# Second layer of a four-layer tower: its recurrent attention split anew between the stage that inverts and the stage that solves

### Which function is being tuned?

```python
q, k, v, w = (x @ Wq.T), (x @ Wk.T), (x @ Wv.T), (x @ Ww.T)     # each split in 8 heads of 32
beta = sigmoid(x @ Wbeta.T + bbeta) * 2.0
g = log_sigmoid(x @ Wg.T + bg)
w = w / (norm(w) + 1e-6)
def step(S, (q_t, k_t, v_t, w_t, beta_t, g_t)):
    S = S - beta_t * outer(S @ w_t, w_t)
    S = S + outer(k_t, v_t)
    res = exp(g_t) * (q_t * 32 ** -0.5) @ S
    return S, res
out = scan(step, ...) @ Wo.T
h = h + out
```

### What was edited?

`householder_attention` now calls five functions. The projections keep k and v, and w and q, of all sequences; the copies of x transposed are no longer kept. The squares and their sums are made sequence by sequence beside the projections, and the scaling of w and q beside the products of the diagonal blocks. The work that doesn't need the inverse (transposing q, k and v, the two score matrices, their masks, and their application to k and v) moves from the last stage into the stage of the inversion: TensorE and ScalarE, with GpSimd for the masks. Score matrices are made by 32-row products of each head on its own rows in place of 128-row products with spread operands, and values come out transposed, head by head, in 32-column products. The last stage keeps the block solve and what depends on it; right sides are summed by VectorE and solutions copied by ScalarE, for all heads. The hardware loops over sequences are written out.

```diff
     with Space(nc) as s:
...
+        wt = s.sb("a1_wt", [T, B, 4, T])
...
+            layer_norm_block(nc, "a1_ln", K.h, xn, beside=first_loads)
+            householder_projections(nc, K, xn, wkv, wwq, wbg, bbg, loads, kv, wq, bg, ss)
+        diagonal_products(nc, K, wq, bg, ss, wt, diag_dram)
+        invert_and_attend_ahead(nc, K, kv, wq, wt, diag_dram, inv_dram)
+        solve_and_attend(nc, K, wo, kv, wq, wt, inv_dram)
     end_of_layer(nc)
+def householder_projections(nc, K, xn, wkv, wwq, wbg, bbg, loads, kv, wq, bg, ss):
...
+                for b in range(B):
+                    if b + 1 < B:
+                        transpose_in(b + 1)
...
+                    nc.tensor.matmul(p_kv[b % 2][:], xt[:, b % 2], wkv[:], start=True, stop=True).then_inc(kv_ps, 1)
...
+                    nc.tensor.matmul(p_wq[b % 2][:], xt[:, b % 2], wwq[:], start=True, stop=True)
+                    nc.tensor.matmul(p_t[b % 2][:, G], xt[:, b % 2], wbg[:], start=True, stop=True).then_inc(w_ps, 1)
+def diagonal_products(nc, K, wq, bg, ss, wt, diag_dram):
...
+            @block.gpsimd
...
+                    g.tensor_tensor(out=heads(bw[:, b % 2]), in0=heads(wq[:, b, 0]), in1=each(bg[:, b, 0:NH]),
+                                    op=ALU.mult).then_inc(bw_ready, 1)
...
+                for b in range(B):
+                    if b + 2 < B:
+                        normal(b + 2)
+                    gated(b)
                     negate(b)
...
+def invert_and_attend_ahead(nc, K, kv, wq, wt, diag_dram, inv_dram):
...
+                def masked(m, triangle):
+                    flat = m.rearrange("s r j t -> s (r j) t")
+                    return g.tensor_tensor(out=flat, in0=flat, in1=per_tile(triangle, NH), op=ALU.mult)
+
+                for b in range(B):
+                    g.wait_ge(copied, 2 * b + 1)
+                    masked(bm[:, b % 2], K.before[:]).then_inc(b_ready, 1)
+                    g.wait_ge(copied, 2 * b + 2)
+                    masked(am[:, b % 2], K.up_to[:]).then_inc(a_ready, 1)
...
+                turned(0)
+                for b in range(B):
+                    unmasked(b)
+                    if b + 1 < B:
+                        turned(b + 1)
+                    if b:
+                        applied(b - 1)
+                applied(B - 1)
...
+                def products(b):
...
+                    for r in range(2):
+                        for j in range(PER):
+                            d = slice(DH * j, DH * j + DH)
+                            nc.tensor.matmul(p_s[:, j, r * T:(r + 1) * T], kvt[d, b % 2, 2 + r], wt[d, b, 2 + r],
+                                             start=True, stop=True)
...
+                def apply(b):
+                    pe.wait_ge(b_ready, b + 1)
...
+                                nc.tensor.matmul(p_r[b % 2][t, 0, h], bm[:, b % 2, r, j, t], kv[:, b, 0, h], start=True,
+                                                 stop=True)
+                    pe.wait_ge(a_ready, b + 1)
...
+                            last = nc.tensor.matmul(p_r[b % 2][DH * j:DH * j + DH, 1, r * T:(r + 1) * T], kv[:, b, 1, h],
+                                                    am[:, b % 2, r, j], start=True, stop=True)
...
+                for b in range(B):
+                    if b + 1 < B:
+                        products(b + 1)
+                    if b + 2 < B:
+                        transposes(b + 2)
+                    apply(b)
+def solve_and_attend(nc, K, wo, kv, wq, wt, inv_dram):
...
+                def right_side(b, c, r):
+                    v.wait_ge(e_ps[r], (NC - 1) * b + c)
+                    nc.vector.tensor_tensor(rr[block_of(c), r], p_c[block_of(c), r, 0], kv[block_of(c), b, 0, r * T:(r + 1) * T],
+                                            ALU.add).then_inc(rr_ready[r], 1)
...
+                def solved(b, c):
                     for r in range(2):
+                        act.wait_ge(x_ps[r], NC * b + c + 1)
+                        nc.scalar.activation(uu[block_of(c), b % 2, r], p_c[block_of(c), r, 1], ACT.Copy
+                                             ).then_inc(uu_ready[r], 1)
...
+                low(0)
+                for b in range(B + 2):
+                    if b < B:
+                        solve(b, 0)
+                    if 0 <= b - 1 < B:
+                        turn(b - 1)
+                    if 0 <= b - 2:
+                        project(b - 2)
+                    if b < B:
+                        earlier(b, 1)
+                        solve(b, 1)
+                    if 0 <= b - 1 < B:
+                        queries(b - 1)
+                    if b < B:
+                        earlier(b, 2)
+                        solve(b, 2)
+                        earlier(b, 3)
+                        if b + 1 < B:
+                            low(b + 1)
+                        solve(b, 3)
+                    if 0 <= b - 1 < B:
+                        values(b - 1)
```

More of the change, by code:

```diff
@@ L1263, in householder_attention @@
[L1263 to L1342, removed]
@@ new lines, in diagonal_products, with heads, each, _ @@
+def diagonal_products(nc, K, wq, bg, ss, wt, diag_dram):
+    NH, DH, PER, CK = 8, 32, 4, 32
+    NC = T // CK
+    with Space(nc) as s:
+        rw = s.sb("a1d_rw", [T, B, NH])
+        bw = s.sb("a1d_bw", [T, 2, NH * DH])
+        neg = s.sb("a1d_neg", [T, B, NH, CK])
+        p_t = [s.ps(f"a1d_p_t{u}", [T, 4, T]) for u in range(2)]
+        p_d = s.ps("a1d_p_d", [T, PER, 512])
+        pd = p_d[:, :, 0:2 * CK].rearrange("t j (g i) -> t j g i", g=2)
+        norm_ready, exp_ready, bg_ready, w_ready, bw_ready, t_ps, wt_ready, d_ps, neg_ready, stored, own = (
+            s.sem("a1d_" + n) for n in ("norm_ready", "exp_ready", "bg_ready", "w_ready", "bw_ready", "t_ps", "wt_ready",
+                                        "d_ps", "neg_ready", "stored", "own"))
+        def heads(a):
+            return a.rearrange("t (h d) -> t h d", d=DH)
+        def each(column):
+            return column.unsqueeze(2).to_broadcast([T, NH, DH])
+        with nc.Block() as block:
+            @block.gpsimd
+            def _(g):
+                g.wait_ge(bg_ready, 1)
+                for b in range(B):
+                    g.wait_ge(w_ready, b + 1)
+                    if b >= 2:
+                        g.wait_ge(t_ps, b - 1)
+                    g.tensor_tensor(out=heads(bw[:, b % 2]), in0=heads(wq[:, b, 0]), in1=each(bg[:, b, 0:NH]),
+                                    op=ALU.mult).then_inc(bw_ready, 1)
@@ L1351, in _ @@
                 nc.scalar.activation(bg[:], bg[:], ACT.Exp, scale=-1.0).then_inc(exp_ready, 1)
+                for b in range(B):
+                    act.wait_ge(t_ps, b + 1)
+                    nc.scalar.activation(wt[:, b], p_t[b % 2][:], ACT.Copy).then_inc(wt_ready, 1)
             @block.vector
             def _(v):
[L1355 to L1364, removed]
@@ L1408, in negate @@
                                             ALU.mult).then_inc(neg_ready, 1)
-                v.sem_inc(t_ps, 2)
-                for p in range(2):
-                    tokens(p, p)
-                with v.Fori(0, B // 2 - 1) as i:
-                    for p in range(2):
-                        tokens(2 * i + p + 2, p)
-                        negate(2 * i + p)
-                for b in (B - 2, B - 1):
-                    negate(b)
-            @block.scalar
-            def _(act):
-                with act.Fori(0, B // 2) as i:
-                    for p in range(2):
-                        b = 2 * i + p
-                        act.wait_ge(t_ps, b + 3)
-                        act.wait_ge(neg_ready, b + 1)
-                        nc.scalar.activation(wts[:, p], p_t[p][:], ACT.Copy).then_inc(wts_ready, 1)
-                        nc.scalar.activation(wt[:, b], p_t[p][:], ACT.Copy).then_inc(kept, 1)
+                chain = Own(v, own)
@@ new lines, in _ @@
+                v.wait_ge(norm_ready, 1)
+                chain.done(nc.vector.tensor_scalar(rw[:], rw[:], 1e-6, None, ALU.add))
+                chain.done(nc.vector.reciprocal(rw[:].rearrange("t b h -> t (b h)"), rw[:].rearrange("t b h -> t (b h)")))
+                for b in range(2):
+                    normal(b)
+                v.wait_ge(exp_ready, 1)
+                chain.done(nc.vector.tensor_scalar(bg[:], bg[:], 1.0, None, ALU.add))
+                chain.done(nc.vector.reciprocal(bg[:].rearrange("t b h -> t (b h)"), bg[:].rearrange("t b h -> t (b h)")))
@@ L1430, in _, with transposes @@
+                nc.vector.tensor_scalar(bg[:, :, 0:NH], bg[:, :, 0:NH], 2.0, None, ALU.mult).then_inc(bg_ready, 1)
+                chain.done(nc.vector.tensor_scalar(bg[:, :, NH:2 * NH], bg[:, :, NH:2 * NH], DH ** -0.5, None, ALU.mult))
+                for b in range(B):
+                    if b + 2 < B:
+                        normal(b + 2)
+                    gated(b)
+                    negate(b)
             @block.tensor
             def _(pe):
-                def transposes(n, p):
```

(223 more changed lines are left out.)

469 lines of the change are left out of this document (174 added, 295 removed).

### Where does the old version spend its time?

One profiled execution on the slowest core, in us unless ns is written; L12 is line 12 of the kernel. 1 busy time (PEld: TensorE's weight loads), 2 busy tenths in 40 slices (PEclk: granted clock), 3 DMA queues, 4 the chain that ended last, 5 costly groups with the idle time before them and its releaser, 6 DMA issues. The chain is left out here.

```text
span 1794.3 us, 29825 instructions
## 1 busy us (share of the span) xinstructions
PE 1024.0 (57%) x8740; PEld 766.9 (43%) x8741; DVE 902.3 (50%) x3104; ACT 460.9 (26%) x1518; POOL 591.4 (33%) x725
## 2 busy tenths in 40 slices
PE   0496739165009999999707223343650399997221
PEld 0264639144006777677605123233550267775111
DVE  3666254354983333333383345535549857775222
ACT  0222315143002222222203101112120078885000
POOL 3231113312004223332007440252001077774774
PEclk9997959687559999999558655566765589998555
DMA  5000012104010000000223121127405044443111
GB/s 159 0 0 1 1 31 58 50 0 94 0 47 10 10 6 6 6 6 6 72 94 90 50 53 52 31 65 229 118 25 96 14 114 133 133 134 91 49 48 58
DMA packets 142752, 100.27 MB, mean 56 GB/s; under 512 B 48976, under 2 KB 129744, under 8 KB 142288
## 3 DMA queue, kind: packets, MB, share of 16 engines
q1 hardware_dynamic: 126544, 66.34, 13.7%
q0 software_dynamic: 16128, 32.99, 6.6%
HBM read 73.08 MB, written 26.21 MB: 55 GB/s over the span
## 5 line engine op out<-in xcount | busy, mean ns | idle before, releaser
L2722 POOL DMA_INDIRECT L_ffn_x_xg<-L_ffn_xn_dram,L_ffn_who x160 | 151.3, 946 | 99.7 <-POOLq L2554 51.2
L1109 POOL DMA_INDIRECT L_ffn_c_og<-L_ffn_o_dram,L_ffn_c_at x160 | 151.8, 949 | 63.9 <-issue 38.6
L2745 PE MATMUL L_ffn_x_p_h<-L_ffn_wgu,L_ffn_x_xgt 128*128 x320 | 101.9, 442 | 0.0
L2849 DVE SCALAR_TENSOR_TENSOR L_ffn_x_hid<-L_ffn_x_sg,L_ffn_x_gate,L_ffn_x_p_h 128x128 f32<-128x128 f32 x160 | 55.5, 347 | 54.1 <-ACT L_ffn_x_sg L2802 52.8
L1138 DVE TENSOR_TENSOR h<-h,L_ffn_c_og 128x128 f32 x96 | 28.2, 294 | 92.3 <-DMA L_ffn_c_og<-L_ffn_o_dram,L_ffn_c_at 92.3
L1721 PE MATMUL a1s_p_q<-a_xt,a_wq 128*128 (+1 forms) x64 | 13.4, 292 | 103.8 <-PEq L1488 103.2
L991 POOL DMA_INDIRECT L_ffn_x_xg<-L_ffn_xn_dram,L_ffn_who x48 | 46.1, 960 | 58.7 <-issue 31.0
L1134 DVE SCALAR_TENSOR_TENSOR h<-L_ffn_c_og,L_ffn_gate,h 128x128 f32 x64 | 22.5, 352 | 82.3 <-DMA L_ffn_c_og<-L_ffn_o_dram,L_ffn_c_at 82.3
L1585 POOL COPY a1s_k<-a_kv 128x128 f32 (+1 forms) x32 | 9.3, 290 | 164.7 <-ACT a1s_qkv L1672 164.6
L2745 PEld LDWEIGHTS L_ffn_x_p_h<-L_ffn_wgu,L_ffn_x_xgt 128*128 128x128 f32 x320 | 55.6, 194 | 13.4 <-issue 0.8
L2797 ACT ACTIVATE L_ffn_x_xgt<-L_ffn_x_p_t 128x128 f32<-128x128 f32 x160 | 31.9, 293 | 94.4 <-PE L_ffn_x_p_t L2738 94.4
(11 more groups left out here) (532 smaller groups left out, 3070.8 us busy)
## 6 DMA issues: line engine op xcount, KB each, us to landing
L_ffn_o_dram<-L_ffn_x_ob SPq DMA_DIRECT2D x104, 128.0 KB, 1.8
L_ffn_wgu<-in_L_ffn_Wg SPq DMA_DIRECT2D x1, 5120.0 KB, 16.7
L_ffn_wgu<-in_L_ffn_Wu SPq DMA_DIRECT2D x1, 5120.0 KB, 31.8
L_ffn_xn_dram<-L_ffn_xn SPq DMA_DIRECT2D x4, 1024.0 KB, 5.5
L_ffn_wd<-in_L_ffn_Wd SPq DMA_DIRECT2D x4, 1024.0 KB, 13.5
L_ffn_x_xg<-L_ffn_xn_dram,L_ffn_who POOLq DMA_INDIRECT x248, 2.7
L_ffn_w2a<-in_L_ffn_W SPq DMA_DIRECT2D x5, 512.0 KB, 11.0
L_ffn_c_og<-L_ffn_o_dram,L_ffn_c_at POOLq DMA_INDIRECT x160, 2.5
```

The lines of the kernel that those rows point to most:

```text
L1109: g.indirect_dma_start(out=og[:, u, r, :], out_offset=None, in_=o_dram, in_offset=bass.IndirectOffsetOnAxis(ap=at[:, u, r:r + 1], axis=0)) ...
L2722: g.indirect_dma_start(out=xg[:, t % DEEP, u, :], out_offset=None, in_=xn_dram, in_offset=bass.IndirectOffsetOnAxis(ap=route.who[:, U * t ...
L2745: nc.tensor.matmul(p_h[u][:, 0:2 * H], xgt[:, t % 2, u, :], wgu[:, expert(pe, experts, t, u)].rearrange("c e n -> c (e n)"), start=True, s ...
L2849: nc.vector.scalar_tensor_tensor(out=hid[:, u], in0=sg[:, u, 0:T], scalar=gate[:, t % 2, u:u + 1], in1=p_h[u][:, H:H + T], op0=ALU.mult, o ...
```

### What were the times without the change?

| what | value |
|---|---|
| time, median of 3 runs | 1796.36 us (1795.95 to 1799.22) |
| the profiled execution's own time | 1796.11 us |
| its span in the trace | 1794.3 us |
| busy over the span: TensorE, VectorE, ScalarE, GpSimd | 57%, 50%, 26%, 33% |
| mean granted TensorE clock | 0.749 of full speed |

### Did it help?

Run time went down by 4.5%.

The changed kernel took 1716.34 us, median of 4 runs (1711.26 to 1716.89), against 1797.46 us before; the ratio is 0.9546, with a 95% interval of 0.9527 to 0.9566. The profiled execution took 1716.89 us, with a span of 1714.8 us. TensorE was busy 56% of it, VectorE 52%, ScalarE 28%, GpSimd 35%; the mean granted TensorE clock fell from 0.749 to 0.699.

What follows compares the result with a forecast made beforehand. The prediction took TensorE's work, more than its waits, to pace the last stage, where most of the change acts. Its sum, 1796 - 154 + 40 - 5 = 1677 us, became a likeliest 1682 us, range 1645 to 1722 us.

Steps and rivals of the forecast that it cites:

- The last stage falls to 185 us: Last stage, 339 us before: 16 sequences of 11 us and a drain make 185 us, 154 us saved.
- the gaps: Last stage: turning, low products, queries, values and output that don't fit between solve steps add about 3.5 us a sequence.
- start and end: Last stage: a drain counted beside 16 sequences of 11 us, within the 185 us; the forecast left 9 us.
- The 1.07 us: Last stage: time of one solve step with little beside it; seven steps take 7.5 us a sequence.
- the sum: Whole kernel: 1796 - 154 + 40 - 5 = 1677 us, from last stage, masks and the work in front.
- Masks on GpSimd lengthen the inversion by 40 us: Inversion: VectorE's products and GpSimd's masks take turns at SBUF; about half of the masks' 81 us, 40 us, is added.
- In front, 15 us go and 10 come: -5: Ahead of the inversion: sums and scaling leave, about 15 us; wider projections with the queries give back about 10 us.
- the wider projections, put at 10 us: In front: wider projections with the queries give back about 10 us.
- Nothing behind the changed part was to move: Stages after the last changed one: the change acts only between 350 and 878 us, so no term for them.
- the 5 us that had been added to the sum: Whole kernel: likeliest time put at 1682 us, not 1677, as several engines' orders have to fit.

### Why was the prediction right in its direction and 34 us too low?

The main cause of the measured outcome is that TensorE, which sets the pace of the last stage, has less to do there: 186.6 us in place of 335.7, and the stage takes 201.8 us in place of 345.3. About half of the net gain is overlap: with the moved work put behind the inversion, the kernel took 1753.5 us, against 1716.3 with it beside and 1797.5 before.

- **The last stage falls to 185 us, 11 us a sequence: seven steps of 1.07 us, and 3.5 us for what doesn't fit in the gaps between them.** Right in direction and nearly in size, in part by luck. The stage gained 143.5 us where 154 were forecast, and a sequence took 11.9 us. The step that failed is the gaps: TensorE's products stood back to back, with 0.24 us of waiting a sequence, so the rest took 4.4 us beside the 7.5 of the steps. 0.9 us more in each of 16 sequences is 14 us, of which start and end gave back 4 (about 5 us where the forecast left 9). The 1.07 us held by luck. It had been read as the distance of VectorE's copies at the end of the last stage of the kernel before, and taken for a chain of hand-overs. The lines below, TensorE's timeline and the windows view of that place (the granted clock is third from the end), show what filled it. At a granted clock of 0.96 a step took 0.88 to 0.90 us, 0.68 or 0.69 of them the product; then the clock fell to 0.50, and a step took 1.07 us, 1.03 of them the product. The prediction has no term for the clock. That the changed kernel's last stage ran at 0.50 from end to end, where the old one had 0.92 on average, is why the steps came out as priced.

```profile
858.27 0.69 PE L1779 MATMUL a1s_p_c<-a1s_uu,a1s_lo 32*32 32x32 f32 x16
859.17 0.68 PE L1791 MATMUL a1s_p_c<-a1s_rr,a1s_xs 32*32 32x32 f32 x16 [0.21 <-DVE a1s_rr L1608]
860.05 1.03 PE L1779 MATMUL a1s_p_c<-a1s_uu,a1s_lo 64*32 64x32 f32 x16 [0.19 <-DVE a1s_uu L1608]
861.12 1.03 PE L1791 MATMUL a1s_p_c<-a1s_rr,a1s_xs 32*32 32x32 f32 x16
```

```profile
856.00:860.00 4.00, 3.64 (x90) 3.05 (x83) 1.41 (x5) 1.29 (x5) 0.00 (x0) 0.96 0.00 0
860.00:863.00 3.00, 2.86 (x48) 2.68 (x48) 0.74 (x3) 0.69 (x3) 0.00 (x0) 0.50 0.02 5
```

- **What the low clock costs is in no term of the sum.** With four idle 128x512 matmuls added to each sequence, the clock rose to 0.77 on average, and a sequence at the high clock took 11.8 us with 3.9 us of idle work in it, as long as one without any. Without that work it would be some 8 us (an estimate: 11.8 less 3.9, or 11.9 by the ratio 5.1 to 7.4 of the part without idle work). The low clock thus costs about 60 us over 16 sequences, again an estimate, and rather less, since the idle matmuls may have filled waits that would then show. No run here held the clock up without adding work, so a kernel that earns these 60 us wasn't shown, and why the clock stayed low is open.
- **Masks on GpSimd lengthen the inversion by 40 us, half of their 81.** Right: 41.8 us. VectorE's products with two inputs in SBUF took 83.2 us in place of 41.4, its sums with one input an unchanged 41.1. With the masks left out the products were back at 41.4 us and the kernel at 1672.6 us, though TensorE and ScalarE worked on beside them. The Trainium skill ("SBUF — State Buffer", section "SBUF: two separate sides") says that the one that comes second on the shared port waits for the whole instruction; the trace agrees, with a product of 0.18 us that took 2.10 beside a mask and ended 0.03 us after it.
- **In front, 15 us go and 10 come: -5.** Wrong: +15.9 us, the largest miss. The 15 us did go: squares, norms and gates between the projections and the diagonal products fell from 20.3 to 5.0 us. But the diagonal products, which took in the scaling and had been given no term, went from 28.3 to 36.1 us, at a granted clock of 0.69 in place of 0.87; how much of this is the scaling and how much the clock wasn't tested. And the wider projections, put at 10 us, grew by 23.4. Their gates had been put into the PSUM bank of the transposes, and TensorE waited 0.86 us a sequence for VectorE to read them, a wait for which the sum had no term. With the gates in banks of their own a sequence took 2.0 us in place of 3.04 and the kernel 1701.5 us.
- **Nothing behind the changed part was to move.** The stages behind took 6.3 us more in the two traces compared (922.3 and 916.0). In the traces of the five experiments, which don't touch them, they took 918 to 921 us, so part of the 6.3 us may be scatter between executions; what it is stays open.

The three misses, 20.9 us in front, 10.5 in the last stage and 6.3 behind, with 1.8 of the inversion and less the 5 us that had been added to the sum, are the 34 us, to within rounding.

### What carries over to other kernels?

Before work is moved beside a VectorE stage, ask which of its operations read two SBUF inputs: these wait for GpSimd, so price them by GpSimd's durations, and consider giving GpSimd's part to another engine if one is free (not tried here). Before a duration is taken from a trace, read the granted clock of those very lines, and after a stage has been cut down to small products read its clock again: a step of 0.9 us at one level was 1.07 at the other. And when a small result shares a bank with the operand of the next round, the round waits for its slowest reader.

### What did the runs show of the hardware?

The records, in which the ends of matmuls are modelled, have TensorE busy 48.8 of each 50 us in the last stage (650 to 700, and 700 to 750), almost without a gap, and the granted clock was 0.50, the lower of its two levels, all along; beside the inversion, with 14.7 us busy of 20 (483 to 503), it was 1.00. Here, then, a high busy share in the records did not go with a high clock. The Trainium skill ("TensorE: Matmul & The Clock Gate", section "What's actually happening") has the clock follow how busy TensorE has been recently; by the busy share of the records this stage doesn't bear that out, and the measurement decides.

Nor is the low level only left over from idle time ahead of the stage. In the changed kernel TensorE stood idle for 43.8 us before it. With the moved work put behind the inversion, the clock was 1.00 from 620 to 630 us and 0.69 from 630 to 635, with TensorE busy 2.9 of the 5 us; from 635 on, through the last stage that followed, it was 0.50.

Eight 32x32 products took 0.69 us at the high level and 1.06 at the low, 1.5 times as long, while a 128x512 matmul went from 1.02 to 2.08 us. And a masked multiplication of 128x1024 on GpSimd, 2.37 us by itself, took 3.14 and 2.56 us in the means of its two groups beside VectorE's products: the waiting goes both ways.
